# Experts stage: two register loads of TensorE placed one tile earlier and apart, rows gathered three tiles ahead

**Profiler page.** One profiled execution on the slowest core, in us unless ns is written; L12 is line 12 of the kernel. 1 busy time (PEld: TensorE's weight loads), 2 busy tenths in 40 slices (PEclk: granted clock), 3 DMA queues, 4 the chain that ended last, 5 costly groups with the idle time before them and its releaser, 6 DMA issues. The chain is left out here.

```text
span 2512.8 us, 41164 instructions
## 1 busy us (share of the span) xinstructions
PE 2105.7 (84%) x11132; PEld 1828.7 (73%) x11132; DVE 1474.8 (59%) x2313; ACT 1502.4 (60%) x2533; POOL 985.9 (39%) x645
## 2 busy tenths in 40 slices
PE   7843179898988989898898989966589898999997
PEld 6732048787877878787787878745478787888886
DVE  5555279797977979797797978556523514020000
ACT  3344218786876878687687868922245454555554
POOL 0020023343433434343343433564345545454453
PEclk9955569999998999999899999978599999999999
DMA  5788774445344444544544353143133525121111
GB/s 201 227 176 199 143 148 91 92 83 111 69 94 98 89 88 76 117 76 84 96 94 94 65 117 72 54 149 120 60 107 102 164 51 151 26 51 26 26 26 23
DMA packets 90758, 247.49 MB, mean 98 GB/s; under 512 B 8825, under 2 KB 43097, under 8 KB 85157
## 3 DMA queue, kind: packets, MB, share of 16 engines
q1 hardware_dynamic: 80640, 227.11, 39.3%
q0 software_dynamic: 8944, 16.91, 3.9%
q10 hardware_dynamic: 960, 0.80, 0.1%
HBM read 182.81 MB, written 61.98 MB: 97 GB/s over the span
## 5 line engine op out<-in xcount | busy, mean ns | idle before, releaser
L901 DVE TENSOR_REDUCE mx<-ps_m 128x1 f32<-128x384 f32 x1196 | 631.6, 552 | 201.6 <-PE ps_m L750 181.3
L598 POOL TENSOR_TENSOR p_lo<-p_f,p_hi 128x768 fp32r<-128x768 f32 x216 | 415.3, 1923 | 780.0 <-ACT p_f L855 780.0
L849 ACT ACTIVATE p_hi<-ps_s 128x768 fp32r<-128x768 f32 x648 | 528.7, 816 | 263.1 <-PE ps_s L764 262.3
L855 ACT ACTIVATE p_f<-ps_s 128x768 f32<-128x768 f32 x648 | 525.8, 811 | 6.8 <-POOL p_lo L598 3.6
L750 PE MATMUL ps_m<-key_hi,query_hi 128*128 128x384 f32 x1230 | 426.1, 353 | 104.8 <-DMA query_hi<-rel_hi_d 85.7
L598 DVE TENSOR_TENSOR p_lo<-p_f,p_hi 128x768 fp32r<-128x768 f32 x432 | 448.1, 1037 | 36.2 <-ACT p_f L855 34.9
L761 PE MATMUL ps_s<-query_hi,key_hi 128*128 128x384 f32 x1296 | 344.6, 347 | 45.6 <-issue 40.6
L750 PEld LDWEIGHTS ps_m<-key_hi,query_hi 128*128 128x128 f32 x1230 | 235.3, 193 | 159.0 <-DMA query_hi<-rel_hi_d 50.0
L774 PE MATMUL ps_o<-p_hi,val 128*65 128x384 f32 x1296 | 338.2, 342 | 4.4 <-POOL p_lo L598 4.4
L764 PE MATMUL ps_s<-query_rest,key_rest 121*128 121x384 f32 x1296 | 336.4, 341 | 0.0
L774 PE MATMUL ps_o<-p_lo,val 128*65 128x384 f32 x1296 | 336.3, 341 | 0.0
(11 more groups left out here) (244 smaller groups left out, 2357.8 us busy)
## 6 DMA issues: line engine op xcount, KB each, us to landing
query_rest<-rel_lo_d SPq DMA_DIRECT2D x36, 864.0 KB
query_rest<-qk_lo_d SPq DMA_DIRECT2D x36, 576.0 KB
query_rest<-qk_hi_d SPq DMA_DIRECT2D x36, 576.0 KB
rel_lo_d<-out_lo SPq DMA_DIRECT2D x6, 1728.0 KB, 31.5
query_hi<-rel_hi_d SPq DMA_DIRECT2D x12, 864.0 KB, 14.4
w_raw__19919<-w_u SPq DMA_DIRECT2D x12, 768.0 KB, 5.3
w_raw__19920<-w_u SPq DMA_DIRECT2D x12, 768.0 KB
w_raw__19921<-w_u SPq DMA_DIRECT2D x12, 768.0 KB, 4.3
```

The source lines that it names most:

```text
L598: engine.tensor_tensor(p_lo[r][:], p_f[idx % 2], p_hi[r][:].bitcast(F32), ALU.subtract).then_inc(lo_done(0, idx)[0], 1)
L849: act.activation(p_hi[r][:], ps_s[:, bank:bank + 2, 0:TB], ACT.Exp).then_inc(hi_ok, 1)
L855: act.activation(p_f[idx % 2], ps_s[:, bank:bank + 2, 0:TB], ACT.Exp).then_inc(f_ok, 1)
L901: dve.tensor_reduce(mx[s // TILES][:, s // 3 % 6, col:col + 1], ps_m[:, c, 0:TB], AX.X, ALU.max).then_inc(mx_ok, 1)
```

**Timings so far.**

| | before |
|---|---|
| median of 3 runs | 2513.64 us (2507.51 to 2515.77) |
| the profiled execution, its own time | 2514.51 us |
| span of the profiled execution | 2512.8 us |
| experts' stage in the trace, busy in 1815 to 2505 us (690 us) | PE 638.5, ACT 354.4, POOL 345.6, DVE 137.6 us |
| granted TensorE clock in that stretch | 0.98 |
| gathers (L1668) | 43, issue to landing 3.3 / 3.6 / 6.7 us (min / median / max) |

**Reference program.**

```python
x = x + conv(ln_c(x))                 # attention over 2304 tokens, 12 heads, projection
t = ln_t(x.reshape(1, 2304, 384))
gates = softmax(t @ Wg + bg)          # 8 experts
topk_g, topk_i = top_k(gates, 2)
combine = scatter_add(zeros, topk_i, topk_g)
h = gelu(einsum('nd,edf->enf', t, W1) + b1[:, None, :])   # d = 384, f = 1536
y = einsum('enf,efd->end', h, W2) + b2[:, None, :]
x = x + einsum('ne,end->nd', combine, y)
```

**Modification.**

`G_RING` goes from three buffers to four. The fourth lies over the statistics of an earlier stage, at the end of the same region. A gather is issued at the same point of GpSimd's queue as before, but for the tile three ahead, and four gathers rather than three are issued before the first `x_low`. TensorE's two register loads for tile s+1 stand in tile s: one after `up` of its second chunk, the other after `up` of its third, each ahead of `turn_z`. Those of the first tile stand ahead of the first `turn_x`.

```diff
+        self.stats_at = sb.at
         self.stats = sb("x1_stats", [P, TILES, 6])
...
-    G_RING = 3
+    G_RING = 4
...
-        x_g = [sb(f"x_g{i}", [P, C]) for i in range(G_RING)]
+        x_g = [sb(f"x_g{i}", [P, C]) for i in range(G_RING - 1)]
+        x_g.append(Place(nc, moe.stats_at, RING_AT)("x_g_last", [P, C]))
...
-                    if G_RING <= u // CHUNKS + 2 < SLOTS:
-                        gather(u // CHUNKS + 2)
+                    if G_RING <= u // CHUNKS + 3 < SLOTS:
+                        gather(u // CHUNKS + 3)
...
         def _(pe):
             at_half, at_piece = {}, {}
+
+            def load_half(s):
+                at_half[s] = pe.value_load(moe.at_half[0:1, s:s + 1], min_val=0, max_val=HALF)
+
+            def load_piece_count(s):
+                at_piece[s] = pe.value_load(moe.at_piece[0:1, s:s + 1], min_val=0, max_val=PIECES * (EXPERTS - 1))
...
             def up(u):
                 s, c = u // CHUNKS, u % CHUNKS
                 if c == 0:
-                    at_half[s] = pe.value_load(moe.at_half[0:1, s:s + 1], min_val=0, max_val=HALF)
-                    at_piece[s] = pe.value_load(moe.at_piece[0:1, s:s + 1], min_val=0, max_val=PIECES * (EXPERTS - 1))
                     pe.wait_ge(xlo_ok, s + 1)
...
+            load_half(0)
+            load_piece_count(0)
             turn_x(0)
             for u in range(UNITS_F + 2):
                 if u < UNITS_F:
                     up(u)
+                ahead = u // CHUNKS + 1
+                if ahead < SLOTS and u % CHUNKS == 1:
+                    load_half(ahead)
+                if ahead < SLOTS and u % CHUNKS == 2:
+                    load_piece_count(ahead)
                 if 1 <= u <= UNITS_F:
                     turn_z(u - 1)
```

**Estimate beforehand.** TensorE was taken to set the pace in the experts' stage: 2513.6 - 23 (gathers) - 25 (loads) + 2 (start) = 2468 us, stated as 2469. The range, its ends not given, allows loads gaining nothing to everything, and surfacing low-part stalls.

**Effect.** New time over old: 0.9831, so faster.

| | before | after |
|---|---|---|
| median | 2510.57 us (4 runs, 2502.52 to 2515.77) | 2470.53 us (4 runs, 2465.84 to 2475.46) |
| ratio | 1 | 0.9831, 95% interval 0.9807 to 0.9856 |
| span of the profiled execution | 2512.8 us | 2468.8 us |
| experts' stage: first `ps_x` matmul to end of last `ps_o` matmul | 1821.39 to 2502.69: 681.3 us | 1821.20 to 2458.53: 637.3 us |

The account below looks back on a forecast made before the run.

Parts of the forecast that it names:

- 15 us of waits: Experts' stage: seven of TensorE's eight waits for gathered rows, some 15 us, all go with gathers one tile earlier.
- slow stretches: Down group after a late gather, 3.65 us where 2.12 is usual: an estimated 1.2 us each time, 8 us, goes.
- 2 us at the start: Stage start: the fourth gather ahead of the first low part costs 1.56 us and 0.30 us of issue, some 2 us.
- two loads at 0.74 us a tile: Tile start: TensorE's 0.49 us gap and an up group of 2.35 us against 2.10 cost 30 us in all.
- four fifths: Register loads: one load alone is mostly covered by work already queued, so 25 us of 30 us is gained.
- the adding of two independent gains: Experts' stage: gathers' 23 us and loads' 25 us are summed, less 2 us at the start, giving 2468 us.
- The rival: Register loads: any one load stalls, two places a tile pay 0.74 us each, time near 2523 us; chance of slower 0.06.

**Why the prediction was right, and which step missed.**

**The measured cause.** Two things were taken off TensorE's path in the experts' stage, and each needed the other. Moving the register loads ahead ended a gap of 0.49 us and a first up group of 2.35 instead of 2.10 us in each tile: a tile went from 15.06 to 14.30 us, some 30 us in all. Gathering three tiles ahead ended seven late gathers, 15.2 us, and 8.5 us lost at half the granted clock behind four of them, and also what the late gathers would have become once the loads were moved. Against that stand 1.2 us at the start and 7.6 us more of waits for low parts. That adds up to 45 us, and the stage became 44.0 us shorter. The four corners, each with its stage in the profile and its ratio to the kernel before:

| | loads at the tile's start | loads early |
|---|---|---|
| gathers two ahead, three buffers | 681.3 us, 1 | 670.1 us, 0.9961 |
| gathers three ahead, four buffers | 662.2 us, 0.9927 | 637.3 us, 0.9831 |

The gathers alone saved 19.1 us of the stage and the loads alone 11.2; together they saved 44.0, which is 13.7 more than the sum. By the ratios of the medians it is 0.73% and 0.39% against 1.69%, 0.57 more than the sum, with intervals of 0.2 to 0.3 either way on each.

**The gathers.** The prediction put 15 us of waits and 8 us of slow stretches behind them, less 2 us at the start: 21 net. The waits went to zero, the start cost 1.2 us (4.8 us of waiting against 3.6), and with the gathers alone the stage was 19.1 us shorter. The slow stretches were sized well, 8.5 us, but not placed as the prediction had them, 1.2 us behind each of seven waits. The granted clock stood at half for 17.1 us behind the four waits of 2.9 to 3.2 us, and not behind the shorter three. Nor did all seven stand beside weight transfers: five did, one beside VectorE's splitting alone, and the one before 2454.57 us beside neither.

**The loads.** The prediction priced two loads at 0.74 us a tile, 30 us, and took four fifths, 25 us, because a single load would mostly be covered by queued work. On top of the gathers the loads brought 24.9 us (662.2 to 637.3), but not for that reason: the gaps and the longer group went completely, and some 7 us came back as waits for low parts (11.5 us against 4.7 with the gathers alone). That the two figures meet is luck.

**The step that missed** is the adding of two independent gains. With the loads alone moved, waits for rows rose from 15.2 to 29.2 us, and only 11.2 us of the stage were gained, where the prediction had 25. A gather was issued 4.4 us before its use and landed in 3.6 us (median); the 0.76 us that the loads cost each tile were nearly all of the margin between the two. The prediction saw late rows only where weights are loaded. Its sum came out all the same, because the change moved the gathers too.

**Why the loads stalled.** Setting them apart was not needed: with both together in the tile before, the time was the same (ratio 0.9827 against 0.9831). Using the registers late was not what helped either: two spare loads at the tile's start, which nothing reads, brought back 20.5 us in 42 gaps. And one load at the tile's start, used at once, left hardly a trace (ratio 0.9830). What counts is how many loads stand at a place and how far TensorE's sequencer is ahead there.

The trace of before records both loads on the sequencer (source: duration in ns, min/median/max):

```profile
L1719 PEldq TENSOR_LOAD <-at_half x43: 297/303/491, 1821.4 to 2480.0; - x43
L1720 PEldq TENSOR_LOAD <-at_piece x43: 297/747/853, 1822.2 to 2480.7; - x43
```

In the tile that starts at 2021.05 us the first load started 1.30 us and the second 0.61 us ahead of the last matmul of the down group. The second took 0.82 us, and the first matmul of up came 0.645 us after it ended, as it did in all 42 tiles behind the first. The long second load makes most of the gap: in the one comparable tile where it took only 0.31 us, at 2449.73, the gap was 0.06 us. It is long only as the second at a tile's start (medians of 0.75 to 0.81 us in the three kernels that have two there, 0.30 us everywhere else, also for the single load at a tile's start). Why it is long there is not shown.

Where nothing stretches it, a load holds the sequencer for 0.64 us: that is the distance from one start to the next with four early loads, of which the load's own record is 0.30 us. The Trainium skill, "DMA: Bandwidth & Descriptors", section "Latency and other measured facts", gives a `tensor_load` a floor of about 600 ns. The distance of 0.64 us agrees with it; the record of 0.30 us lies below it, and there the measurement decides.

The lead comes from the wait for the low part ahead of `down`. That wait sits on a register instruction, and the sequencer stands at it: in all 43 tiles of before, the one ahead of the first chunk's down group, which is the last group ahead of the next tile's start, came less than 0.1 us after the end of the low part it waits for. With four early loads the gaps that reached TensorE were six, each in the unit behind a wait of about 0.95 us for a low part. No run moved that wait, so what moving it would bring stays open.

**The rival.** The strongest way to slower, that any one load drains the queue so that two places cost twice, did not happen: with the two loads early, together or apart, no place shows a gap, and a single load at the tile's start took 0.30 us. Something near it does happen to the second of two loads at the tile's start.

**The new waits.** Behind the start, what TensorE still waits for longest is GpSimd beside VectorE's weight splitting, in the timeline after the change:

```profile
2089.28 2.12 POOL L1685 DMA_INDIRECT out<-y_sb,sidx  x1 [0.16 <-issue]
2091.70 1.83 POOL L1670 DMA_INDIRECT x_g<-xn_d,gidx  x1 [0.30 <-issue]
2093.56 1.95 POOL L1680 TENSOR_TENSOR h_lo<-h_f,h_hi 128x512 fp32r<-128x512 f32 x1
2095.74 1.50 PE L1755 MATMUL ps_o<-w_ring,h_hi 128*128 x7 [0.95 <-POOL h_lo L1680]
```

A scatter, a gather and a low part take 2.12, 1.83 and 1.95 us in a row, where an undisturbed tile has 1.59, 1.07 and 1.28, and TensorE waits 0.95 us for the low part. Before the change TensorE stood waiting for the rows of that same gather: in one such tile the low part ended at 2004.13 us and the rows let TensorE go on only at 2007.02, so a late low part cost nothing.

The Trainium skill, "SBUF — State Buffer", section "SBUF: two separate sides", says that GpSimd and a VectorE instruction in a two-port mode or with two SBUF inputs exclude each other at a shared pair of ports; a GpSimd instruction that reads SBUF counts for the second case. The slower times agree with it, as VectorE was splitting from 2083.43 to 2094.39 us without a longer break; no run here took the splitting away, so the cause is not shown.

**What to carry to other kernels.**

When two small waits stand on one engine's path, look at the margin of the second before adding up: the gap that is removed may be the slack that a transfer lives on, and the pair is then worth more, or one alone less, than the rows say. A register load costs the engine only what sticks out over the sequencer's lead, so place it behind a long run of instructions that wait for nothing, and count the loads at each place; whether they stand apart or are used at once mattered nothing here. Read the load's own record too: the same load took 0.30 us at one place and 0.75 at another. After a late transfer is mended, look for the next wait in the same tiles: its cost was hidden under the old one.

**What the runs showed of the hardware.**

- A register load from SBUF on TensorE's queue holds the sequencer for 0.64 us, of which its own record is 0.30 us (four early loads); the second of two at a tile's start read 0.75 us at the median. It does not appear as busy time, and can vanish entirely: both loads of a tile early and together cost nothing over loads set apart; 84 more at that early place cost 7.7 us of the stage (645.2 against 637.5), 86 more at the tiles' starts 22.9 us (660.4 against 637.5).
- A wait for a semaphore that sits on a register instruction holds TensorE's sequencer: the instruction ahead of `down` came less than 0.1 us after the low part it waits for in 124 of 129 units after the change.
- Behind a gap of 0.5 us the first group of nine matmuls also reads longer, 2.35 against 2.10 us, at a granted clock of 1.00; half as much again as the gap is lost.
- Behind waits for rows of 2.9 to 3.2 us the granted clock stood at half, 17.1 us in all, and behind waits of 0.3 to 1.7 us in the same trace it stayed at 1.00.
- With VectorE splitting weights, GpSimd's issue of a gather took 1.83 us instead of 1.06 and its 128x512 subtraction up to 2.57 us instead of 1.29.
